# A linear-attention block and its feed-forward layer: GpSimd's order, the denominators' place, and a new fill and end

**Trace summary.** The page is one execution under the profiler, slowest core; times in us unless marked ns, Lnnn a source line. Parts: engine busy times, 40 slices in busy tenths (PEclk is TensorE's granted clock), DMA queues, the critical chain, the costliest instruction groups (busy, mean ns, idle before and its releaser), DMA issues.

```text
span 184.8 us, 8639 instructions
## 1 busy us (share of the span) xinstructions
PE 168.2 (91%) x3637; PEld 123.9 (67%) x3637; DVE 144.6 (78%) x380; ACT 134.8 (73%) x323; POOL 118.7 (64%) x212
## 2 busy tenths in 40 slices
PE   5997888889899999989998999989999998898980
PEld 4854757664588649856686668855887567756870
DVE  6649997979987997788788888789597959767124
ACT  2669958686888989779876988698977941625751
POOL 5225453266754599369966798469835993895882
PEclk9999999999999999999999999999999999999996
DMA  4895000000000001000010001000010002000103
GB/s 111 219 246 162 7 5 2 4 4 4 5 4 4 4 5 34 26 5 4 4 57 4 4 4 61 2 4 4 7 61 4 4 0 62 4 4 0 57 4 114
DMA packets 8076, 6.06 MB, mean 33 GB/s; under 512 B 347, under 2 KB 7014, under 8 KB 8038
## 3 DMA queue, kind: packets, MB, share of 16 engines
q1 hardware_dynamic: 8016, 5.51, 10.6%
q10 hardware_dynamic: 22, 0.01, 0.0%
HBM read 3.41 MB, written 2.10 MB: 30 GB/s over the span
## 4 chain that ended last, share of the span: by engine, by line
PE 46%; POOL 24%; DVE 11%; issue 10%; ACT 7%; POOLq 1%; DVEq 0%; ACTq 0%
PE bank_a L1182 6%; PE bank_s L1097 5%; POOL tr L418 4%; PE bank_b L1170 4%; PE bank_a L1170 4%; PE bank_o L1125 4%; PE bank_s L961 3%; POOL qkcum L431 3%; PE bank_c L1139 2%; POOL w_out L446 2%; DVE sm L756 2%; POOL r_t L398 2%; DVE t L835 2%; POOL res L424 2%; POOL o_sb L452 2%
## 5 line engine op out<-in xcount | busy, mean ns | idle before, releaser
L756 DVE TENSOR_TENSOR sm<-bank_s,causal 128x1024 f32<-128x1024 f32 x32 | 38.7, 1208 | 4.8 <-PE bank_s L1097 4.8
L1182 PE MATMUL bank_a<-w2c,act_h 128*128 128x128 f32 x224 | 27.6, 276 | 0.8 <-ACT act_h L606 0.8
L1182 PEld LDWEIGHTS bank_a<-w2c,act_h 128*128 128x128 f32 x224 | 26.1, 192 | 1.9 <-ACT act_h L606 1.6
L1125 PE MATMUL bank_o<-sm,vtwo 128*32 128x64 f32 x1024 | 24.1, 220 | 0.2 <-issue 0.2
L1097 PE MATMUL bank_s<-qm,kT 32*64 32x128 f32 x1024 | 22.5, 279 | 2.0 <-DVE kT L764 1.0
L1125 PEld LDWEIGHTS bank_o<-sm,vtwo 128*32 128x32 f32 x1024 | 18.6, 110 | 3.3 <-issue 2.6
L1097 PEld LDWEIGHTS bank_s<-qm,kT 32*64 32x64 f32 x1024 | 15.7, 131 | 5.6 <-DVE qm L791 1.6
L431 POOL TENSOR_TENSOR qkcum<-qT,kcum 128x512 f32<-128x512 f32 x8 | 10.2, 1280 | 12.9 <-DVE kcum L772 9.2
L418 POOL TENSOR_SCALAR tr<-t,r_t,nb_t 128x128 f32<-128x128 f32 x32 | 17.7, 563 | 0.4 <-POOL nb_t L411 0.2
L592 ACT ACTIVATE z<-t,r_t 128x128 f32<-128x128 f32 x32 | 10.3, 390 | 9.4 <-POOL r_t L398 9.4
L395 POOL TENSOR_SCALAR ve_t<-mv_t 128x4 f32<-128x4 f32 (+1 forms) x9 | 3.5, 387 | 21.2 <-DVE mv_t L730 21.1
(11 more groups left out here) (166 smaller groups left out, 439.9 us busy)
## 6 DMA issues: line engine op xcount, KB each, us to landing
y<-o_sb SPq DMA_DIRECT2D x7, 256.0 KB, 2.4
x_all<-L_attn_x SPq DMA_DIRECT2D x3, 256.0 KB, 2.9
q_sb<-L_ffn_fc_q SPq DMA_DIRECT2D x2, 256.0 KB, 5.2
s_row<-L_ffn_fc_scales SPq DMA_DIRECT2D x2, 256.0 KB, 7.2
y<-o_sb SPq DMA_DIRECT2D x2, 128.0 KB, 1.9
w_raw<-L_attn_Wk SPq DMA_DIRECT2D x1, 64.0 KB, 2.6
w_raw<-L_attn_Wq SPq DMA_DIRECT2D x1, 64.0 KB, 2.5
w_raw<-L_attn_Wv SPq DMA_DIRECT2D x1, 64.0 KB, 2.6
```

Of the source, the lines that this page charges most:

```text
L756: nc.vector.tensor_tensor(sm[c % 2][:].rearrange("p g b q -> p g (b q)"), bank_s[:].rearrange("p (g j) q -> p g (j q)", g=QUADS)[:, :, 0:B ...
L1125: last = nc.tensor.matmul(bank_o[32 * g:32 * g + 32, queries], slot(vtwo[:, G % 2, half, :], i, c, g), sm[c % 2][:, g, 2 * half + i, :], s ...
L1182: last = nc.tensor.matmul(fc2_bank(U)[:, tile(c)], act_h[:, i, tile(c)], w2c[:, i, :], start=i == 0, stop=i == FB - 1)
```

**Starting point.**

| | before |
|---|---|
| median of 3 runs | 186.79 us (186.71 to 187.02) |
| the profiled execution | 186.63 us |
| its span in the trace | 184.8 us |
| PE busy | 168.2 us, 91% of the span |
| PE weight loads | 123.9 us, 67% |
| DVE busy | 144.6 us, 78% |
| ACT busy | 134.8 us, 73% |
| POOL busy | 118.7 us, 64% |
| chain that ended last | PE 46%, POOL 24%, DVE 11%, issue 10%, ACT 7% |

**Reference program.**

```python
q = phi(ln(x) @ Wq.T + bq); k = phi(ln(x) @ Wk.T + bk); v = ln(x) @ Wv.T + bv   # phi(a) = elu(a) + 1
num = tril(q @ k.T) @ v + q @ S                  # S: sum of k outer v of the earlier chunks
den = sum(q * cumsum(k))
t = x + ln((num / den) @ Wo.T + bo)              # ln: (a - mean) / sqrt(var + 1e-5)
w1, w2 = (q1 - 128) * s1, (q2 - 128) * s2        # 128 -> 512 and 512 -> 128, from int32
z = silu((ln(t) * gamma + beta) @ w1 + b1) @ w2 + b2
y = t + ln(t + 0.5 * z)
```

**Change tried.**

- In the loop, from step 2 on, GpSimd runs scale_x(n + 2) between rstd_a and rstd_t, instead of scale_x(n + 3) at the end of the step.
- PE sums the denominators of group n + 1 behind group n's fourth numerators instead of ahead of the next scores; DVE inverts them behind scale_o.
- Fill: GpSimd multiplies three of four heads of the first queries by the head mask (spread_first) in DVE's place, the set-up of w1 is split around it, x's third group is loaded ahead of q2 and s2, its statistics come earlier on DVE, one pair of warm-up matmuls goes, and the steps of groups 1 and 2 are reordered on PE, ACT and DVE.
- The wait of fc2 for the fourth quarter of silu moves behind its third matmul.
- End: the last norm's mean squares come from DVE's statistics (moments_u) for the last three units instead of from ACT's squares; the last unit's two tiles get a bank each and are finished one after the other; part of the last residual goes from GpSimd to DVE.

```diff
 def xT_bank(G):
-    return (bank_b, bank_o, bank_a)[G][:] if G < 3 else bank_c[:]
+    return (bank_b, bank_o, bank_b)[G][:] if G < 3 else bank_c[:]
...
-def fc2_bank(U):
-    return bank_a[:] if U < LAST else a_bank(U)
+def fc2_bank(U, c=0):
+    if U <= LAST:
+        return bank_a[:] if U < LAST else a_bank(U)
+    return score_bank(3) if c % 2 == 0 else score_bank(0)
...
     sp.dma_start(s1_row[:], s1[0].partition_broadcast(P)).then_inc(q1_here, 16)
+    load_x(2, 3, x_here[2])
     sp.dma_start(q2_sb[:], q2.rearrange("(k p) n -> p k n", p=P)).then_inc(q2_here, 16)
...
                  s2.rearrange("k n -> (k n)").partition_broadcast(P)).then_inc(q2_here, 16)
-    load_x(2, 3, x_here[2])
     load_x(3, NG, x_here[3])
...
+    def spread_first():
+        pool.wait_ge(qT_ready, 1)
+        pool.wait_ge(jmask_ready, 1)
+        for j in range(1, JH):
+            last = nc.gpsimd.tensor_scalar(qm[0][:, 1:, j, :], qT[0][:].rearrange("p (t q) -> p t q", q=P)[:, 1:, :],
+                                           jmask[:, j:j + 1], 1.0, ALU.mult, ALU.mult)
+        last.then_inc(qm_pool, 1)
     def setup_w1():
...
         nc.gpsimd.tensor_scalar(w1[:], q1_sb[:], -128.0, 1.0, ALU.add, ALU.mult).then_inc(w1_step, 1)
+    def scale_w1():
         pool.wait_ge(w1_step, 1)
         nc.gpsimd.tensor_tensor(w1[:], w1[:], s1_row[:], ALU.mult).then_inc(w1_step, 1)
+    def weigh_w1():
         pool.wait_ge(w1_step, 2)
...
-    pool.wait_ge(scores_in_psum, 1)
+    pool.wait_ge(xn_ready, 2)
     setup_w1()
+    pool.wait_ge(kT_ready, 1)
+    spread_first()
     products(0)
+    scale_w1()
+    scale_x(2)
     pool.wait_ge(qT_ready, 2)
+    weigh_w1()
     setup_w2()
     products(1)
-    scale_x(2)
...
         rstd_a(n - 1)
+        if 2 <= n and n + 2 < NG:
+            scale_x(n + 2)
         rstd_t(n - 1)
...
             output(n - 2)
-        if n + 3 < NG:
-            scale_x(n + 3)
...
     residual(LAST)
+    rstd_u(LAST - 1)
     norm_t_res(LAST + 1)
-    residual(LAST + 1)
-    rstd_u(LAST - 1)
     rstd_u(LAST)
...
     rdT_out(0)
+    normalise_x(2)
     act.wait_ge(w1c_in_psum, 1)
...
     setup_w2()
-    normalise_x(2)
+    xT_out(2)
     ktok_out(1)
-    xT_out(2)
     finish_w2()
...
             xT_out(n + 1)
-            rdT_out(n)
+        rdT_out(n)
         k_out(n + 1)
+        if n == 1:
+            q_out(n + 1)
         v_out(n + 1)
         normalise_t(n - 1)
-        q_out(n + 1)
+        if n >= 2:
+            q_out(n + 1)
         hT_out(n - 1)
         vtok_out(n + 1)
-        if n == 1:
-            rdT_out(n)
         qm_out(n + 1, 0, 0)
...
     silu(LAST, 3)
-    squares_u(LAST - 1)
     for i in range(FB):
         silu(LAST + 1, i)
-    squares_u(LAST)
-    squares_u(LAST + 1)
...
                 lambda c: mv_x[:, G * TILES + c, :], x_stats, x_mv, G)
+    def stats_x2():
+        dve.wait_ge(x_here[2], 16)
+        dve.wait_ge(x_mv, 2)
+        for c in range(TILES):
+            last = nc.vector.bn_stats(stat_x[:, c, :], x_all[:, 2 * TILES + c, :])
+        last.then_inc(x_stats, 1)
+    def collect_x2():
+        dve.wait_ge(x_stats, 3)
+        for c in range(TILES):
+            last = nc.vector.bn_aggr(mv_x[:, 2 * TILES + c, :], stat_x[:, c, :])
+        last.then_inc(x_mv, 1)
...
         last.then_inc(o_ready, 1)
+    def moments_u(U):
+        dve.wait_ge(u_ready, U + 1)
+        moments(slots(U), lambda c: u[:, late(U), c, :], stat_u[:, late(U)], lambda c: mv_u[:, late(U), c, :],
+                u_stats, u_ss, U - LAST + 1)
+    def first_of_last_residual():
+        U = LAST + 1
+        dve.wait_ge(t_nb, U + 1)
+        for c in slots(U):
+            last = nc.vector.tensor_scalar(tr[:, 1, c, :], t[U % 4][:, c, :], r_t[:, 0, c:c + 1],
+                                           nb_t[:, c:c + 1], ALU.mult, ALU.add)
+        last.then_inc(tr_ready, 1)
+        dve.wait_ge(tr_ready, U + 1)
+        nc.vector.tensor_tensor(res[:, 1, part(U), :], tr[:, 1, part(U), :],
+                                b2h_row[:, None, :].to_broadcast([P, size(U), D]), ALU.add).then_inc(res_ready, 1)
+    def last_residual():
+        U = LAST + 1
+        dve.wait_ge(res_ready, U + 1)
+        for k, c in enumerate(slots(U)):
+            if k == 0:
+                dve.wait_ge(half_in_psum, 1)
+            else:
+                dve.wait_ge(fc2_in_psum, U + 1)
+            nc.vector.tensor_tensor(u[:, 1, c, :], fc2_bank(U, c)[:, tile(c)], res[:, 1, c, :], ALU.add).then_inc(u_half, 1)
+            dve.wait_ge(u_half, k + 1)
+            last = nc.vector.bn_stats(stat_u[:, 1, c, :], u[:, 1, c, :])
+        last.then_inc(u_stats, 1)
+        dve.wait_ge(u_stats, 3)
+        for c in slots(U):
+            last = nc.vector.bn_aggr(mv_u[:, 1, c, :], stat_u[:, 1, c, :])
+        last.then_inc(u_ss, 1)
...
     phi_k(0)
-    spread_q(0, 1, 1)
+    stats_x2()
     mask_scores(0, 0)
     cumulate_k(0)
+    collect_x2()
     mask_scores(0, 1)
...
     mask_scores(0, 3)
-    stats_x(2)
+    invert_den(1)
+    setup_b1()
     scale_o(0)
     mask_scores(1, 0)
-    setup_b1()
     attention_out(0)
     stats_a(0)
-    invert_den(1)
+    mask_scores(1, 1)
     state_out(1)
     first_residual(0)
-    mask_scores(1, 1)
...
             phi_k(n + 1)
-            cumulate_k(n + 1)
         phi_q(n + 1)
         mask_scores(n, 3)
+        if n == 1:
+            cumulate_k(n + 1)
         spread_q(n + 1, 1, 0)
-        invert_den(n + 1)
         if n == 1:
...
         scale_o(n)
+        invert_den(n + 1)
         if n + 3 < NG:
...
     second_residual(LAST - 1)
+    moments_u(LAST - 1)
+    last_output(LAST - 1)
+    first_of_last_residual()
     second_residual(LAST)
-    second_residual(LAST + 1)
-    last_output(LAST - 1)
+    moments_u(LAST)
+    last_residual()
     last_output(LAST)
...
         if G == 2:
-            pe.wait_ge(ktok_ready, 2)
+            pe.wait_ge(w1c_ready, 1)
         elif G > 2:
...
             pe.wait_ge(k_read, 1)
-        if G == 2:
-            pe.wait_ge(rden_ready, 2)
         once(pe, a_ready, G - 2)
...
             pe.wait_ge(rden_ready, 1)
-            pe.wait_ge(a_ready, 1)
         else:
...
         elif k == 1:
-            pe.wait_ge(qm_dve, 1)
+            pe.wait_ge(qm_pool, 1)
             pe.wait_ge(qm_act, 1)
...
         elif c == 0:
-            pe.wait_ge(qm_dve, G)
+            pe.wait_ge(qm_dve, G - 1)
             pe.wait_ge(qm_act, JH + G)
...
             pe.wait_ge(sm_ready, k)
-        if k == 4 or k == 8:
-            pe.wait_ge(rdT_ready, G)
-        if G >= 2 and c == 2:
+        if k == 4:
+            pe.wait_ge(rdT_ready, 1)
+        if G >= 1 and c == 2:
             pe.wait_ge(rdT_ready, G + 1)
...
                 pe.wait_ge(ktok_ready, U + 3)
-            fourth(pe, act_ready, U, 3)
+            fourth(pe, act_ready, U, 2)
         for c in cs:
             for i in range(FB):
-                last = nc.tensor.matmul(fc2_bank(U)[:, tile(c)], act_h[:, i, tile(c)], w2c[:, i, :],
+                if c == slots(U)[0] and i == FB - 1:
+                    fourth(pe, act_ready, U, 3)
+                last = nc.tensor.matmul(fc2_bank(U, c)[:, tile(c)], act_h[:, i, tile(c)], w2c[:, i, :],
                                         start=i == 0, stop=i == FB - 1)
...
             last.then_inc(fc2_in_psum, 1)
+        elif U > LAST:
+            last.then_inc(half_in_psum, 1)
...
     nc.tensor.transpose(bank_s[:, 4, 0:7 + FB], vec_rows[:], ident[0:7 + FB, 0:7 + FB]).then_inc(cols_in_psum, 1)
-    warm_up(2, P)
     transpose_x(0)
...
     numerators(0, 1)
+    setup_w1()
     widen_rden(0)
...
     numerators(0, 2)
-    setup_w1()
+    denominators(1)
+    setup_b1()
     numerators(0, 3)
     scores(1, 0)
-    setup_b1()
     output_projection(0)
+    transpose_x(2)
     transpose_k(1)
-    denominators(1)
-    transpose_x(2)
+    widen_rden(1)
+    scores(1, 1)
     accumulate_state(1)
-    scores(1, 1)
...
         project_k(n + 1)
+        if n == 1:
+            project_q(n + 1)
         project_v(n + 1)
...
             fc2(n - 2, (2, 3))
-        else:
-            project_q(n + 1)
         numerators(n, 0)
...
         numerators(n, 1)
-        if n == 1:
-            widen_rden(n)
         scores(n, 3)
...
         fc1(n - 1, 1)
-        denominators(n + 1)
         scores(n + 1, 0)
         numerators(n, 3)
+        denominators(n + 1)
         fc1(n - 1, 2)
...
     scores(LAST, 1)
-    fc2(LAST - 2, (0, 1))
+    fc2(LAST - 2, (0, 1, 2))
     numerators(LAST, 0)
     scores(LAST, 2)
-    fc2(LAST - 2, (2, 3))
+    fc2(LAST - 2, (3,))
     numerators(LAST, 1)
...
     fc2(LAST, (0, 1))
-    fc2(LAST + 1, (2, 3))
+    fc2(LAST + 1, (2,))
+    fc2(LAST + 1, (3,))
...
```

More of the change, by code:

```diff
@@ L127, in build @@
         ss_u = sb("ss_u", [P, 2, TILES])
+        stat_u = sb("stat_u", [P, 2, TILES, 6])
+        mv_u = sb("mv_u", [P, 2, TILES, 2])
         ve_u = sb("ve_u", [P, 2, TILES])
@@ L200, in build @@
         qm_first = sem("qm_first")
```

(15 more changed lines are left out.)

**Outcome.** Faster: a run takes 0.52% less time than it did.

| | before | after |
|---|---|---|
| median of 16 runs each | 186.25 us (185.81 to 187.02) | 185.56 us (184.28 to 187.04) |
| ratio to before | | 0.9948, 95% interval 0.9929 to 0.9967 |
| the profiled execution, its span | 186.63, 184.8 us | 187.04, 185.3 us |
| PE, DVE, ACT, POOL busy | 168.2, 144.6, 134.8, 118.7 us | 169.7, 147.7, 132.1, 119.1 us |

The change made the kernel 0.7 us faster (186.25 - 185.56). By the ratio of the table that is half a per cent, small, but its interval lies clear of 1. The profiled execution of after is its slowest run, and the 16 runs are not spread evenly: four took 184.28 to 184.35 us at a mean granted clock of 0.994 to 0.997, ten took 185.49 to 185.62 at 0.979 to 0.988, and two took 186.46 (0.988) and 187.04 (0.973).

The account below looks back on a forecast made before the run. The prediction took TensorE to bound most of the span, with a slower loop through GpSimd in the middle steps. Gains of 2.0 + 1.0 + 0.4 = 3.4 us took 186.8 to 183.4 us, range 181.6 to 185.6.

Parts of the forecast that it names:

- The constants move into GpSimd's idle time: Loop: x's constants move into GpSimd's 2.58 us idle before t's root; three steps give at most 2.4 us, 2.0 counted.
- the floor: Loop: the time of a step with TensorE full, 19.40 us, which the step of 20.20 us exceeds by 0.8 us.
- Fill: 1.0 us gained: Fill and the step behind it: VectorE loses the first queries' spread, statistics and denominators come earlier, a warm-up goes; 1.0 us.
- The strongest way to end slower: GpSimd's spread behind w1's set-up delays second scores; denominators stall widening: 0.3 us in seven steps, 1.5 in fill; about 190.
- End: 0.4 us gained: End: the last root waits for ScalarE's squares; VectorE's statistics with one tile at a time gain 0.4 us.

**Why the prediction was wrong.**

The forecast was 183.4 us, as the sum of 2.0 us gained in the loop, 1.0 in the fill and 0.4 at the end. The kernel took 185.56 against 186.25 before (medians of 16 runs), 0.7 us faster instead of 3.4. (The forecast counted from the 186.8 us of three runs; that part of the miss is only 0.5 us of level.) The step that failed is the fill's: it counted what leaves VectorE, and put at nothing what GpSimd would then do beside VectorE, the wait of TensorE that follows from it, and the clock.

The main cause of the outcome is one order in the fill. GpSimd's set-up of w2 (from its int32 rows) came to run beside VectorE's scan of k for the second group, which then took 2.31 us instead of 1.26. The products wait for that scan, the denominators for the products, and the change had put the denominators ahead of the fourth numerators. So TensorE stood idle for 1.34 us at 26 us, and behind that hole, in the profiled run, its granted clock was 0.55 and 0.59 over 28 to 36 us, where before it was 1.00. With GpSimd's set-up of w2 moved behind the products, and nothing else, the kernel took 183.24 us, the hole was 0.31 us and the clock 1.00. That is 2.3 us below the changed kernel, of the 2.7 us that were missing, and 3.3 below the kernel before on the chip of that run (186.53).

The clock's share was measured by itself. Three matmuls that compute nothing, put into the hole, left the denominators' start within 0.1 us, and the clock stayed at 1.00 in the profiled run. That kernel took 184.64 us in the median and 184.34 in its faster runs, where the changed kernel's own four fastest runs lie too (184.28 to 184.35). So the fall of the clock costs 0.9 us between the medians, 1.2 from the median to the level without it, and 2.7 in the profiled run, which was the slowest. That the clock fell in the same place in the other eleven slower runs is taken from their times and their lower mean clock (0.979 to 0.988 against 0.994 to 0.997), and no trace shows it.

- **"The constants move into GpSimd's idle time", 2.0 us over three long steps of the loop: right.** The four loop steps in which a span can be compared gave 2.04 us (80.27 to 78.23). Before, three of them took 20.2 to 20.4 us and one 19.47; after, each takes 19.55, where the floor was read as 19.40. The reason was right too: GpSimd starts the root of the attention's norm 0.09 us behind its statistics instead of 1.4. This move alone, put into the kernel before, took 183.76 us against 186.53, 2.8 us less (interval 2.0 to 3.3), of which the loop is 2.06. The 0.15 us that are left over the floor are a new wait, for VectorE's spread of the queries. With the move alone, where TensorE still does the denominators ahead of the next scores, that wait isn't there, and the step takes 19.47.
- **"Fill: 1.0 us gained": wrong, and here the forecast failed.** In the profiled run the widening of group 2's inverse denominators, the mark behind the fill, came 2.21 us later than before. At full clock, with the matmuls that compute nothing in the hole, it came 0.5 us earlier (51.81 - 51.33). With the set-up of w2 moved it came 1.6 us earlier (51.81 - 50.21), more than the forecast. A second wait of the same kind went unseen: in the step behind the fill VectorE's spread of the queries runs beside GpSimd's products, takes 2.26 us instead of 1.48, and TensorE waits 1.28 us for it instead of 0.34. No run takes this wait away, so its price isn't known.
- **The strongest way to end slower: wrong in form, near in place.** It had GpSimd's spread of the first queries wait for w1's loads, and the later denominators stall the widening in every step. The spread ran at 14.4 us behind a wait for VectorE and not for loads, and no wait of the widening is in the list of TensorE's waits. The denominators' new place did hurt, but in the fill alone: with the fourth numerators ahead of them there, the kernel took 183.85 us.
- **"End: 0.4 us gained": wrong.** The end lost 0.33 us. TensorE did end 0.4 us sooner, but the last unit's residual now waited for norm constants that GpSimd made only behind another root (177.5 us), and the finish behind TensorE grew from 5.3 to 6.2 us. With the residual and the two engines' order put back, on top of the moved set-up of w2, the kernel took 182.72 us and the end 52.6 instead of 53.06, against 52.72 before. What is left of the end's change is thus worth 0.1 us in these single traces.
- **The range.** 181.6 to 185.6 us held the median by 0.04 us, and that was luck: two losses that it didn't have in it happened to stop there. With the two orders put right the change gains 3.8 us (186.52 to 182.72), so the gain was there to be had, in the loop and the fill.

The Trainium skill, page "SBUF — State Buffer", section "Who interferes with whom", says that a VectorE instruction with two SBUF inputs contends with a GpSimd instruction that reads SBUF. The trace agrees: the scan reads two tiles (ones and kT), and a single scan instruction took 0.68 us in the median and 1.69 at most, this beside GpSimd's multiplication of w2. With that multiplication moved away, none of the 16 took over 0.69.

What stays open: how the other early changes share the fill's gain, since none was run alone; what the second wait in the step behind the fill costs; and why with the same order the mean clock was lower in twelve runs of sixteen and not in four.

**What to carry to other kernels.**

Where a change moves a wait of TensorE, look at the granted clock of the stretch behind it: here a hole of 1.34 us was followed by a loss of 2.7 us in the profiled run. A few matmuls that compute nothing, of just the hole's length, tell the clock's share from the wait's; twice as many only put a new delay in the hole's place. Before work is moved between VectorE and GpSimd, look at what runs beside it, since both may get slower. A bundle of small moves hides its parts: here one move of four instructions gave 2.8 us alone, and an order in the fill and one at the end ate most of what the bundle could give.

**What the runs showed of the hardware.**

- Behind a hole of 1.34 us, in a stretch in which TensorE was busy for 2.66 of 4 us, the granted clock fell to 0.50 and stayed there from 29 to 35 us though TensorE was busy throughout. With the fourth numerators ahead of the denominators, and a hole of 1.00 us, it was 1.00 in the trace; three runs of four had a mean of 0.989 to 0.992, the fourth 0.982, and that one was 1.6 us longer. With the set-up of w2 moved, and a hole of 0.31 us, three were at 0.990 to 0.993, and the fourth at 0.989 and 1.5 us longer; whether that one was the clock isn't shown.
- VectorE's scan (two instructions) took 1.26 us with GpSimd idle and 2.31 beside GpSimd's multiplication, which itself took 1.52 us there and 1.27 where it ran behind the products.
- VectorE's spread of the queries (three instructions, one SBUF input and a column of the mask) took 1.48 us before and 2.26 us beside GpSimd's products, which took 1.42 us there and 1.27 us before.
